# A graph-attention kernel on one core: TensorE's cyclic step list cut four steps later

### Which function is being tuned?

```python
# layer 0
out = relu(x @ mlp1_w + mlp1_b); res = out
out = elu(gat(relu(out), None, W_fc, a_fc)) + res          # kernel: layer 0
out = relu(out @ mlp2_w + mlp2_b); res = out
out = relu(elu(gat(relu(out), adj, W_hand, a_hand)) + res) # kernel: layer 1
x = layernorm(x + out)
# each attention of the later layers, per head:
h = x @ W                                  # kernel step "h"
e = leaky_relu(f1[:, None] + f2[None, :])  # f1, f2: scores of h ("rows", "score")
att = softmax(where(adj > 0, e, -big))     # "step", "T", "N"
out = elu(att @ h)                         # "heads", "heads_n", "combine", "quotient"
x = layernorm(x + out)
```

### What was edited?

The list of TensorE begins with `heads.3.0.0`; the four steps ahead of it stand at the end of the list. A step that crosses the cut loses one tilde, so each works on the same graph as before and the order in which TensorE does its work is the same. Its loop jumps back between `rows.1` and `heads.3.0.0`, no longer between `h.1.1` and `score.3`. All banks are renumbered by four. The rest of the diff only breaks lines elsewhere.

```diff
     "tensor": """
-        ~~score.3 ~h.1.2 ~h.1.3 ~rows.1 ~~heads.3.0.0 ~~heads.3.1.0 ~score.1 ~~heads_n.3.0.0 ~~heads.3.2.0
+        ~~heads.3.0.0 ~~heads.3.1.0 ~score.1 ~~heads_n.3.0.0 ~~heads.3.2.0 ~~heads_n.3.0.1 ~~heads_n.3.1.0
...
-        ~rows.3 h.1.0 h.1.1""",
+        wide_out.0.3 ~oT skip.3 ~wout.0 ~wout.1 mlp2.0 mlp2.1 ~xT.3 ~h.3.0 ~h.3.1 ~h.3.2 ~h.3.3 ~rows.3 h.1.0
+        h.1.1 ~score.3 h.1.2 h.1.3 rows.1""",
```

More of the change, by code:

```diff
@@ L34 @@
     "sync": """
-        ~~f1.3.0 ~~f1.3.1 ~~f1.3.2 ~~f1.3.3 ~fw.1 ~f1.1.0 ~~fw.4 ~~f1.4.0 ~~f1.4.1
-        ~~f1.4.2 ~fw.2 ~~f1.4.3 ~f1.2.0 fw.0 ~f1.2.1 ~f1.2.2 f1.0.0 ~f1.2.3 ~f1.2.4 ~f1.2.5 ~f1.2.6 ~f1.2.7
-        ~fw.3""",
+        ~~f1.3.0 ~~f1.3.1 ~~f1.3.2 ~~f1.3.3 ~fw.1 ~f1.1.0 ~~fw.4 ~~f1.4.0 ~~f1.4.1 ~~f1.4.2 ~fw.2 ~~f1.4.3
+        ~f1.2.0 fw.0 ~f1.2.1 ~f1.2.2 f1.0.0 ~f1.2.3 ~f1.2.4 ~f1.2.5 ~f1.2.6 ~f1.2.7 ~fw.3""",
     "tensor": """
-        ~~score.3 ~h.1.2 ~h.1.3 ~rows.1 ~~heads.3.0.0 ~~heads.3.1.0 ~score.1 ~~heads_n.3.0.0 ~~heads.3.2.0
@@ L40 @@
[L40 to L49, removed]
@@ L50 @@
-        wide_out.0.2 wide_out.0.3 ~oT skip.3 ~wout.0 ~wout.1 mlp2.0 mlp2.1 ~xT.3 ~h.3.0 ~h.3.1 ~h.3.2 ~h.3.3
-        ~rows.3 h.1.0 h.1.1""",
+        ~~heads.3.0.0 ~~heads.3.1.0 ~score.1 ~~heads_n.3.0.0 ~~heads.3.2.0 ~~heads_n.3.0.1 ~~heads_n.3.1.0
+        ~~heads_n.3.1.1 ~~heads.3.0.1 ~~heads.3.1.1 ~~heads_n.3.2.0 ~~heads.3.3.0 ~~heads_n.3.2.1
+        ~~heads.3.2.1 ~~heads.3.3.1 ~~heads_n.3.3.0 ~~heads_n.3.3.1 ~~skip.0 xT.0 ~res.0 ~wide_out.1.0 ~res.1
+        ~wide_out.1.1 ~wide_out.1.2 ~wide_out.1.3 mlp1.0 mlp1.1 mlp1.2 mlp1.3 ~~xT.4 ~~h.4.0 ~~h.4.1 ~~h.4.2
@@ new lines @@
+        ~~h.4.3 ~xT.2 ~skip.2 ~~rows.4 ~h.2.0 ~h.2.1 ~h.2.2 ~~score.4 ~h.2.3 h.0.0 ~rows.2 h.0.1 h.0.2
+        ~score.2 h.0.3 ~~heads_n.4.0.0 rows.0 ~~heads.4.0.0 ~~heads_n.4.0.1 ~~heads.4.1.0 ~~heads.4.0.1
+        ~~heads_n.4.1.0 ~~heads.4.1.1 ~~heads.4.2.0 ~~heads.4.2.1 ~~heads_n.4.1.1 ~~heads_n.4.2.0
+        ~~heads.4.3.0 ~~heads_n.4.2.1 ~~heads.4.3.1 score.0 ~all_v.0 ~all_v.1 ~~heads_n.4.3.0 ~~~skip.4
+        ~~heads_n.4.3.1 ~heads.2.0.0 ~heads.2.0.1 ~heads.2.1.0 ~all_v.2 ~all_v.3 ~heads.2.2.0 ~heads.2.1.1
@@ L52 @@
+        ~heads.2.2.1 ~heads.2.3.0 den wide_out.0.0 ~heads.2.3.1 ~heads.2.4.0 ~heads.2.5.0 ~heads.2.4.1
+        wide_out.0.1 ~skip.1 ~heads.2.6.0 ~heads.2.5.1 ~heads.2.6.1 ~heads.2.7.0 ~heads.2.7.1 wide_out.0.2
+        wide_out.0.3 ~oT skip.3 ~wout.0 ~wout.1 mlp2.0 mlp2.1 ~xT.3 ~h.3.0 ~h.3.1 ~h.3.2 ~h.3.3 ~rows.3 h.1.0
+        h.1.1 ~score.3 h.1.2 h.1.3 rows.1""",
     "vector": """
@@ L83 @@
     "gpsimd": """
-        load_x ~~rest2.3.0 ~~rest2.3.1 ~~rest2.3.2 ~~rest2.3.3 ~~~store_y ~~rstd.3 ~rstd.1 ~~rest2.4.0 ~~rest2.4.1
-        ~~rest2.4.2 ~~rest2.4.3 ~rest2.2.0 ~rest2.2.1 ~rest2.2.2 ~rest2.2.3 pT_sum.0 pT_sum.1 pT_sum.2 ~rstd.2
-        load_res ~~rstd.4""",
+        load_x ~~rest2.3.0 ~~rest2.3.1 ~~rest2.3.2 ~~rest2.3.3 ~~~store_y ~~rstd.3 ~rstd.1 ~~rest2.4.0
+        ~~rest2.4.1 ~~rest2.4.2 ~~rest2.4.3 ~rest2.2.0 ~rest2.2.1 ~rest2.2.2 ~rest2.2.3 pT_sum.0 pT_sum.1
+        pT_sum.2 ~rstd.2 load_res ~~rstd.4""",
 }
```

### What does the profiler show before the change?

The page is one execution under the profiler, slowest core; times in us unless marked ns, Lnnn a source line. Parts: engine busy times, 40 slices in busy tenths (PEclk is TensorE's granted clock), DMA queues, the critical chain, the costliest instruction groups (busy, mean ns, idle before and its releaser), DMA issues.

```text
span 4486.3 us, 125998 instructions
## 1 busy us (share of the span) xinstructions
PE 4020.5 (90%) x48676; PEld 3119.6 (70%) x48676; DVE 3716.9 (83%) x7308; ACT 2598.4 (58%) x4935; POOL 1009.6 (23%) x716
## 2 busy tenths in 40 slices
PE   6899998899899999999999999999999999999974
PEld 4677766777767677767677667777667777676763
DVE  5688888888888888888888888888888888888886
ACT  2556555656555656555666555665556565556552
POOL 0122212222222222212222212222122222222221
PEclk8999999999999999999999999999999999999987
DMA  2111111111111111111111111111112111111110
GB/s 73 44 42 49 56 42 46 58 41 49 53 44 47 54 41 54 51 42 51 51 39 58 46 42 57 46 45 56 41 46 58 41 50 53 44 46 53 40 48 29
DMA packets 108206, 215.97 MB, mean 48 GB/s; under 512 B 17824, under 2 KB 19616, under 8 KB 107744
## 3 DMA queue, kind: packets, MB, share of 16 engines
q1 hardware_dynamic: 93120, 158.25, 11.5%
q0 software_dynamic: 13824, 50.34, 3.4%
q10 hardware_dynamic: 800, 0.00, 0.0%
HBM read 190.58 MB, written 17.96 MB: 46 GB/s over the span
## 4 chain that ended last, share of the span: by engine, by line
PE 61%; DVE 16%; issue 10%; ACT 7%; DMA 5%; DVEq 0%; ACTq 0%; POOL 0%; SPq 0%; POOLq 0%
PE bank L1122 32%; PE bank L1203 19%; ACT tm L1056 4%; DMA f_rows<-f_dram 3%; PE bank L1231 3%; DVE tm L844 3%; PE bank L1248 3%; PE bank L1114 3%; DVE nm L850 3%; DVE regionB L830 2%; DVE regionC L837 2%; DMA f_dram<-rows 1%; ACT rows L1008 1%; DVE mx L680 1%; ACT xTB L958 1%
## 5 line engine op out<-in xcount | busy, mean ns | idle before, releaser
L1056 ACT ACTIVATE tm<-f_rows,steep 128x512 bf16<-128x512 f32 x2048 | 1291.0, 712 | 86.1 <-PE bank L1203 42.3
L1203 PE MATMUL bank<-regionC,tm 128*128 128x65 bf16 x12288 | 494.8, 203 | 187.3 <-DVE regionC L837 161.1
L1203 PEld LDWEIGHTS bank<-regionC,tm 128*128 128x128 bf16 x12288 | 463.9, 104 | 202.3 <-issue 197.0
L596 POOL TENSOR_TENSOR regionC<-regionC 128x520 bf16<-128x520 f32 x256 | 392.0, 1550 | 937.5 <-DVE regionC L837 937.5
L590 POOL TENSOR_TENSOR rstd<-ve,minus_half 128x4 f32<-128x4 f32 x128 | 142.7, 1114 | 1998.9 <-DVE ve L809 1998.9
L1203 PE MATMUL bank<-regionC,nm 128*128 128x65 bf16 x12288 | 467.2, 197 | 48.5 <-DVE nm L850 48.5
L1203 PEld LDWEIGHTS bank<-regionC,nm 128*128 128x128 bf16 x12288 | 431.5, 100 | 60.5 <-issue 32.9
L1122 PE MATMUL bank<-wx,regionA 128*128 128x256 f32 (+1 forms) x2048 | 462.5, 381 | 1.9 <-DVE wx L632 1.9
L1122 PE MATMUL bank<-regionA 128*128 128x512 f32 x1024 | 461.7, 599 | 0.0
L1203 PEld LDWEIGHTS bank<-regionB,tm 128*128 128x128 bf16 x12288 | 400.8, 97 | 50.8 <-issue 41.8
L844 DVE TENSOR_TENSOR tm<-tm,maskT 128x2048 bf16<-128x2048 bf16 x256 | 363.9, 1421 | 74.3 <-ACT tm L1056 73.7
(11 more groups left out here) (155 smaller groups left out, 7065.2 us busy)
## 6 DMA issues: line engine op xcount, KB each, us to landing
f_rows<-f_dram SPq DMA_DIRECT2D x576, 256.0 KB, 3.3
x_in<-in_x_dram POOLq DMA_DIRECT2D x32, 512.0 KB, 4.3
xB<-in_x_dram POOLq DMA_DIRECT2D x32, 512.0 KB, 4.4
out_dram<-tC POOLq DMA_DIRECT2D x32, 512.0 KB, 3.4
w<-in_L_gnn_mlp_w_dram SPq DMA_DIRECT2D x2, 512.0 KB, 6.8
regionC<-in_adj_dram SPq DMA_DIRECT2D x1, 1024.0 KB, 8.6
wx<-in_L_gnn_W_fc_dram SPq DMA_DIRECT2D x1, 1024.0 KB, 10.8
f_dram<-rows SPq DMA_DIRECT2D x64, 2.0 KB
```

Of the source, the lines that this page charges most:

```text
L596: gp.tensor_tensor(flat(x2, t), flat(x1, t), upper(x1, t), ALU.subtract).then_inc(L[l].rest2_ready.sem, 1)
L1056: act.activation(tm[tm_slot[job]][:, t, :], f1_rows[f1_slot["f1", l, h]][:, :], ACT.Relu, scale=STEEP, bias=L[l].steep[:, t, h:h + 1]).the ...
L1203: last = pe.matmul(out[:, t * n:(t + 1) * n], w[:, j, t * P:(t + 1) * P], x, start=(t == 0 and j == 0 and part == 0), stop=(t == NT - 1 an ...
```

### How long did it take before?

| what | value |
|---|---|
| median of 3 executions | 4489.43 us (4486.64 to 4494.09) |
| profiled execution, its own time | 4487.84 us |
| its span in the trace | 4486.3 us |
| TensorE matmul busy | 4020.5 us, 90% |
| VectorE busy | 3716.9 us, 83% |
| ScalarE busy | 2598.4 us, 58% |
| mean granted TensorE clock | 0.952 of full speed |
| chain that ended last, by engine | PE 61%, DVE 16%, issue 10%, ACT 7%, DMA 5% |
| one round, between two products of `score.3` (2097.54 and 2232.35) | 134.8 us |
| VectorE's `dg` of layer 3 in the second of these rounds | starts 2230.15, 0.22 us |
| first load of layer 3's score rows, same round | issued from 2230.83; such loads land after a median of 3.3 us |
| ScalarE's first `step.3` activations, same round | start 2236.59, straight behind the last copy of `h.1` (2236.30, 0.39 us) |

### Faster or slower?

The kernel now needs 0.93% less time.

| | before | changed |
|---|---|---|
| median | 4491.76 us (4 executions) | 4453.39 us (4 executions) |
| ratio | | 0.9907, 95% interval 0.9890 to 0.9923 |
| span of the profiled execution | 4486.3 us | 4456.2 us |
| TensorE matmul busy | 4020.5 us | 3998.6 us |
| mean granted clock | 0.952 | 0.957 |

One of the four executions of the changed kernel ran at a granted clock of 0.553 and took 6834.52 us: its median counts it, the ratio does not. The other three took 4448.55, 4449.04 and 4457.74 us, and the profiled one is the slowest of them, so the traces differ by 30 us.

The account below looks back on a forecast made before the run. A chain through TensorE was taken to set the pace where the change acts; 28 jumps at 1.6 us give 45 us, so 4489 - 45 = 4444 us, in 8 of 10 cases between 4428 and 4474.

Parts of the forecast that it names:

- there is a stop of 1.88 to 1.90 us that waits for nothing, and the chain runs through it: Ahead of score.3, TensorE stops with no wait the trace shows, 27 times, 51.1 us in all, on the chain to heads.3.0.0.
- so I take it for the price of the jump back: The stop ahead of score.3, at the end of TensorE's list, is the cost of its loop's jump back, about 1.9 us.
- a jump of 1.9 us fits into the wait of about 5 us ahead of heads.3.0.0 and costs nothing: Between rows.1 and heads.3.0.0 TensorE idles anyway, 161.1 us over 32 rounds, so the moved jump is free there.
- 28 jumps at 1.6 us: Sum of the gain: 1.6 us won at each of 28 jumps, 45 us, taking 4489 to 4444 us.
- the head loop is dense, and right behind a jump its instructions may arrive too late: At heads.3.0.0, 128 instructions in 3.63 us might stutter 1 us more than the 1.6 won: 4517 us; slower given 0.08.
- the score rows land too late for all of it: Score rows land about 3.3 us after issue, leaving step.3.0 about 0.8 to 1.1 us of room in one round, not 1.9.

### Why the time came out in the range

The changed kernel took 0.9907 (0.9890 to 0.9923) of the time before, about 42 us less than 4491.76 by that ratio. It was forecast at 4444 us in a range of 4428 to 4474 and measured at 4453.39.

**Main cause.** The jump back of TensorE's loop takes about 3.5 us, before and after. Before, 1.9 us of it stood in the open ahead of `score.3`, 51.1 us in 27 rounds; now it lies whole in the 5.6 us for which TensorE waits for the heads of layer 3 anyway. The cut alone does this: with the loop's code padded to slot 172, the place where the old loop lies in its 16 KB block of 256 instructions, the old list takes 1.0003 of the time before, with the stop, and the changed list 0.9853, with a jump of 3.79 us that costs nothing.

The change also moved the loop's beginning by 30 instructions, to slot 202 by count, and this has an effect of its own, which differs by list:

| | slot 172 | slot 202 | slot 0 |
|---|---|---|---|
| old list: ratio | 1.0003 | 0.9854 | 0.9862 |
| old list: median jump, us | 3.41 | 0.37 | 0.36 |
| changed list: ratio | 0.9853 | 0.9907 | 0.9872 |
| changed list: median jump, us | 3.79 | 3.65 | 0.37 |

All but the changed list at slot 202, which is the changed kernel as it stands, were padded. With the old list of steps the shift to slot 202 cures the stop by itself, as the jump is short there. In the changed kernel it did not shorten the jump, and it took back a part of the gain: 0.9907 against 0.9853.

**Step: "there is a stop of 1.88 to 1.90 us that waits for nothing, and the chain runs through it."** Right. Without it `score.3` comes 1.84 us earlier in a round.

**Step: "so I take it for the price of the jump back."** Right for this kernel, wrong as a fixed price. The jump's own record takes a median of 3.49 us before, and 1.9 us of it show, since TensorE still has work that was issued ahead of it. With the list cut one step later than before, where 0.24 us of such work are left, 3.5 us show (94.2 us in 27 rounds, ratio 1.0088). But the same old list with its code at slot 202 or 0 has a jump of 0.37 us, and so has, at 0.45 us, the list cut ahead of `mlp2.0` (0.9871). The long jump is the one whose target has still to be fetched: it ends 1.35 to 1.55 us after a packet of code that starts behind the jump has landed, while ahead of each short one such a packet had started 1.4 to 12 us before. The prediction never asked where the loop's code lies, which any change to the length of the written-out rounds ahead of it moves.

The page "Advanced Engine Details and Errata" of the Trainium skill, section "ISA Cache", states lines of 16 KB, 256 instructions each, and the records of the instruction queue here agree: 439 packets of 7.19 MB in all, 16.4 KB each. "Runtime: NRT & Kernel Launch" of the Trainium skill, section "Instruction fetch mechanics", states that a taken branch whose target is not in the current window stalls until the target is fetched. The long jumps of 3.0 to 4.1 us here agree; in the kernels with the short one the fetch came ahead of the jump.

**Step: "a jump of 1.9 us fits into the wait of about 5 us ahead of heads.3.0.0 and costs nothing."** Right, and with room for twice the length: the jump takes up to 3.98 us there, and the heads start 5.90 us or more after it begins. With the changed list at slot 172 they start 6.07 to 6.08 us after a jump of 3.79 us begins, at slot 0 6.08 to 6.09 us after one of 0.37 us.

**Step: "28 jumps at 1.6 us."** Near in sum, and partly by luck: its terms were off both ways. There are 27 jumps, as the 28th round leaves the loop. Up to the heads a round gained more than the stop, 1.93 us, since the clock no longer falls behind it: `h.1.0` to `h.1.3` went from 147.8 to 125.2 us busy. That took 0.72 us a round off the stretch from `score.3` to `rows.1`, while the wait behind it grew by 0.63. Then 0.91 us was lost behind the heads' start, which the sum did not hold, and 1.02 us a round is left in the traces instead of 1.6.

**Step: "the head loop is dense, and right behind a jump its instructions may arrive too late."** This stood as the way to the other side, and it is what took part of the gain. In 14 rounds the changed kernel stops behind the 25th product of the heads, 7.9 us in all. Such a round takes 15.46 us from the heads to `xT.0`, one without takes 14.51, so it loses more than the stop. In the round with a stop that was looked at, the granted clock was 0.50 to 0.51, the 1.2 GHz level, over the first 8 us from the heads' start; in one without it was 0.50 over the first 4 us and 0.75 over the next. The code was late there: in these 14 rounds the second packet of code behind the jump started 5.32 to 6.22 us after it, and the product behind the stop 1.25 to 1.57 us after that packet had landed; in the ten rounds with a long jump and no stop it started after 4.17 to 5.33 us. It is a matter of landing: the same list padded to slot 172 has one such stop, behind the 39th product, and padded to slot 0 it has none in the loop. Against their 0.9853 and 0.9872 the changed kernel gives away 0.35 to 0.54% by its own landing, about 16 to 24 us. That is little: the changed kernel's instructions with nothing but empty ones added, which left no trace, came to 0.9942 on another chip.

**Step: "the score rows land too late for all of it."** Right in the round looked at: ScalarE's step.3.0 waited 1.04 us for its row load (start 2092.86), which it had not before. The wait of TensorE at the heads grew by 21.9 us over the span.

**What stays open.** Why the fetch of the jump's target comes ahead of the jump in some kernels. Worked out from the length of the loop, the jump stands 172 + 3168 - 13 x 256 = 12 instructions into its block in the old kernel, 11 with the changed list at slot 172, and about 17 with the cut one step later, all long; with the loop at slot 0 it stands at 96 or 95, both short. In between the count does not decide: the old list at slot 202 stands at 42 and is short in every round, the changed kernel stands at about 41 and is long in 24 rounds of 27. No run varied this by itself. Nor does the number of blocks fetched decide: it is 14 a round in the old kernel and with the old list at slot 202. Why the later stretch from `xT.4` to `heads_n.4` (+0.38 us a round) grew was not tried either; with the landings at 0, 172 (changed list) and 202 (old list) that stretch is back at 25.41 to 25.42 us.

### What carries over to other kernels?

Idle time that waits for nothing, once a round and at a loop's jump, can be dealt with in two ways, and both work here. One is to lay the jump where the engine waits anyway (0.9853, with the landing held at slot 172). The other is to make the jump short by where the code lies: pad the loop's first instruction to one or two other slots and time that (0.9862 at slot 0, 0.9854 at slot 202, the list untouched). The duration of the jump's own record in the trace says which of the two happened; the lack of a stop does not. A change that only rearranges steps also moves the code behind it, so a gain or loss of 1% from it is not yet the step order's; the control is both lists at the same landing.

### What did the runs show of the hardware?

- The jump back of a loop of 3167 to 3174 instructions of TensorE takes 0.34 to 0.47 us or 3.0 to 4.1 us; three rounds in all the traces lie between, at 0.68, 0.96 and 1.29 us. For one and the same list it is 0.37 or 3.4 us, by the slot in a 16 KB block at which the loop begins.
- A long jump ends 1.35 to 1.55 us after a packet of code lands that started 0.57 to 1.61 us behind the jump's beginning. How much of it shows depends on the work issued ahead of it: 1.9 us before, 3.5 us with the cut one step later, nothing ahead of a wait of 5.6 us.
- Dense code behind a jump can run out at the end of a block: behind the 25th product for a loop at slot 202, behind the 39th at slot 172, 0.15 to 0.83 us each, and not in every round.
- A stop can cost more than its length. Behind the 1.9 us stop, eight products of `h.1` took 2.01 us in some rounds and up to 3.69 us in others, with a mean granted clock of 0.57 in such a stretch, and 1.00 in one of the fast ones.
- `pe.nop(nofuse=True)`, 32 times in front of a product, left no record in the trace and no delay.
